# Quantised feed-forward layer: gate before up, 16-bit integer roundings, LayerNorm in the same stage, down products by tokens

**Profile.** How to read it: one execution, slowest core, us unless ns; L and a number is a source line. 1 busy time by engine, 2 the same in 40 slices (tenths; PEclk the granted TensorE clock), 3 DMA queues, 4 the chain that set the end, 5 groups by cost and what they waited for, 6 DMA issues and landing times. The chain is left out here.

```text
span 1723.6 us, 26986 instructions
## 1 busy us (share of the span) xinstructions
PE 1237.2 (72%) x9768; PEld 849.6 (49%) x9768; DVE 1055.3 (61%) x2144; ACT 769.7 (45%) x1459; POOL 879.3 (51%) x1056
## 2 busy tenths in 40 slices
PE   5480066899842999755798957579999774699994
PEld 4230024555532899644455535455555543466653
DVE  4669783899756011064799967738888388444421
ACT  2357005677641445334466646356666441122220
POOL 4200403666621655465466549445665344588885
PEclk9695577899975999876699979889999697799998
DMA  2000000000002788411000000100000003144442
GB/s 82 14 0 0 0 0 8 1 2 2 2 4 81 201 232 226 119 41 39 1 2 2 2 15 1 36 2 2 2 2 2 10 25 125 50 91 95 94 105 24
DMA packets 51795, 74.93 MB, mean 43 GB/s; under 512 B 8170, under 2 KB 31603, under 8 KB 51283
## 3 DMA queue, kind: packets, MB, share of 16 engines
q1 hardware_dynamic: 35858, 55.01, 9.9%
q0 software_dynamic: 15808, 18.24, 6.7%
HBM read 57.09 MB, written 16.12 MB: 42 GB/s over the span
## 5 line engine op out<-in xcount | busy, mean ns | idle before, releaser
L1481 PE MATMUL ps<-topk_up_sb,topk_wu 128*128 128x512 f32 x256 | 116.6, 599 | 0.7 <-ACT topk_up_sb L1380 0.7
L587 POOL TENSOR_TENSOR l3x_prob<-l3x_prob,l3x_rden 128x1232 f32<-128x1232 f32 x32 | 71.9, 2248 | 78.5 <-DVE l3x_rden L720 78.5
L1598 DVE TENSOR_TENSOR sb_xnT<-topk_ga,ps 128x512 f32<-128x512 f32 x64 | 44.0, 687 | 110.3 <-ACT topk_ga L1387 110.3
L587 POOL TENSOR_TENSOR l2x_prob<-l2x_prob,l2x_rden 128x1232 f32<-128x1232 f32 x32 | 71.9, 2247 | 74.8 <-DVE l2x_rden L720 74.8
L1325 POOL DMA_INDIRECT out<-topk_shared,l3f_route_slots x64 | 100.2, 1566 | 17.5 <-issue 16.7
L681 ACT ACTIVATE l3x_pt<-ps 77x512 f32<-77x512 f32 x128 | 72.4, 590 | 71.9 <-PE ps L631 71.9
L1387 ACT ACTIVATE topk_ga<-ps 128x512 f32<-128x512 f32 x64 | 38.3, 599 | 147.9 <-PE ps L1481 147.9
L1984 DVE TENSOR_TENSOR l1f_g_y<-ps,l1f_g_wd 128x256 f32<-128x256 f32 x39 | 16.5, 424 | 141.2 <-PE ps L1940 141.2
L933 PE MATMUL ps<-l0f_gate,l0f_wT 128*128 x48 | 24.3, 659 | 109.0 <-DVE l0f_gate L852 108.9
L587 POOL TENSOR_TENSOR l1x_prob<-l1x_prob,l1x_rden 128x1232 f32<-128x1232 f32 x32 | 71.9, 2248 | 58.3 <-DVE l1x_rden L720 58.3
L681 ACT ACTIVATE l2x_pt<-ps 77x512 f32<-77x512 f32 x128 | 72.5, 590 | 55.2 <-PE ps L631 55.2
(11 more groups left out here) (485 smaller groups left out, 3543.6 us busy)
## 6 DMA issues: line engine op xcount, KB each, us to landing
l1f_g_wd<-l1f_W SPq DMA_DIRECT2D x39, 322.0 KB, 4.0
l1f_g_wu<-l1f_W SPq DMA_DIRECT2D x39, 256.0 KB, 3.7
topk_wu<-l3f_W SPq DMA_DIRECT2D x16, 512.0 KB, 4.3
l1f_y_rows<-l1f_g_y SPq DMA_DIRECT2D x39, 128.0 KB, 4.0
topk_wd<-l3f_W SPq DMA_DIRECT2D x16, 256.0 KB, 2.8
l3f_rows<-l3f_route_own_rows SPq DMA_DIRECT2D x1, 2304.0 KB, 8.0
sb_x<-x SPq DMA_DIRECT2D x1, 2048.0 KB, 7.8
l1f_rows<-l1f_route_own_rows SPq DMA_DIRECT2D x1, 2048.0 KB, 9.5
```

The source lines that it names most:

```text
L587: pool.tensor_tensor(prob[n % 4][:], prob[n % 4][:], rden[n % 2][:].unsqueeze(2).broadcast_to([P, HEADS, KEYS]), ALU.mult).then_inc(normed, 1)
L1481: ins = pe.matmul(ps[:, 2 * (c % 2) + i, :], wu[g % W][:, (i * CX + c) * P:(i * CX + c + 1) * P], xgT[g % 2][:], start=True, stop=True)
L1598: v.tensor_tensor(xh[g % 2][:, c, :], gx[c % 2][:], ps[:, 2 * (c % 2) + 1, :], ALU.mult).then_inc(x_ready, 1)
```

**Starting point.**

| what | value |
|---|---|
| time, median of 3 runs | 1727.63 us |
| the profiled execution's own time | 1725.34 us |
| its span in the trace | 1723.6 us |
| PE (TensorE) busy | 1237.2 us, 72% |
| DVE (VectorE) busy | 1055.3 us, 61% |
| ACT (ScalarE) busy | 769.7 us, 45% |
| POOL (GpSimd) busy | 879.3 us, 51% |

**Task.**

```python
def act_qdq(x):
    qmax = 2.0 ** (ACT_BITS - 1) - 1.0
    scale = jnp.maximum(jnp.max(jnp.abs(x)) / qmax, 1e-12)
    return jnp.clip(jnp.round(x / scale), -qmax - 1.0, qmax) * scale

x = act_qdq(x)                                  # x = _layernorm(x), [32, 128, 128]
up = act_qdq(x @ lpbq_dequant(w_up).T)          # 128 -> 384
gate = act_qdq(x @ lpbq_dequant(w_gate).T)      # 128 -> 384
sig = fixed_qdq_u16(jax.nn.sigmoid(gate))       # round to 1/65536, at most 65535/65536
gate = act_qdq(gate * sig)
o = act_qdq(gate * up)
return o @ lpbq_dequant(w_down).T               # 384 -> 128
...
x = x + jnp.tanh(g_xattn[0]) * _L0_xattn_ref(_layernorm(x, axis=-1), ctx_1024, L0_xattn_W, L0_xattn_b)
x = x + jnp.tanh(g_ffn[0]) * _L0_ffn_ref(_layernorm(x, axis=-1), L0_ffn_w_gate, L0_ffn_w_up, L0_ffn_w_down)
```

**Modification.**

- The separate `layernorm` stage is gone; its work runs inside `quantised_ffn`, and the maximum of `xnT` is taken block by block.
- The weights are loaded and rounded in `concat_linear`, in five VectorE pieces that stand behind its residual additions.
- All gate products come ahead of all up products; both use two groups of three PSUM banks in turn. `up` and `gate` are laid out by blocks of 3 x 512 columns.
- A rounding is one pass with an integer output: 16 bits for gate, for gate times sigmoid and for up, 32 bits for the sigmoid. Products are taken of the whole numbers, and the scales are carried in small columns.
- The first 3 of 8 blocks of the two products are made by GpSimd, which first copies the 16-bit operand to f32.
- The last rounding is one VectorE pass (plus `MAGIC`) and one ScalarE pass (minus `MAGIC`); its scale goes into the factor of the residual addition.
- The down products have the tokens stationary (128 at a time), so their result has tokens on partitions and no transposes follow.

The core of the diff; what it removes stands in the kernel above. The functions are shown in the order of their engines: VectorE, GpSimd, ScalarE, TensorE.

```diff
-def layernorm(nc, t, stage):
...
 def concat_linear(nc, t, d):
...
+            sp.dma_start(wraw[:], d["l0f_W"]).then_inc(weights, 16)
...
+            def quantise_weights(b):
+                if b == 0:
+                    v.wait_ge(weights, 16)
+                    v.tensor_reduce(wscale[:], w3, X, ALU.max, apply_absolute_value=True).then_inc(w_steps, 1)
+                elif b == 1:
+                    v.wait_ge(w_steps, 1)
+                    v.tensor_scalar(wscale[:], wscale[:], 1.0 / 7.0, 1e-12, ALU.mult, ALU.max).then_inc(w_steps, 1)
+                    v.wait_ge(w_steps, 2)
+                    v.reciprocal(winv[:], wscale[:]).then_inc(w_steps, 1)
+                elif b == 2:
+                    v.wait_ge(w_steps, 3)
+                    v.tensor_tensor(w3, w3, winv[:].unsqueeze(2).broadcast_to([P, NW, WB]), ALU.mult).then_inc(w_steps, 1)
+                elif b == 3:
+                    v.wait_ge(w_steps, 4)
+                    v.tensor_scalar(wraw[:], wraw[:], MAGIC, MAGIC, ALU.add, ALU.subtract).then_inc(w_steps, 1)
+                elif b == 4:
+                    v.wait_ge(w_steps, 5)
+                    v.tensor_tensor(w3, w3, wscale[:].unsqueeze(2).broadcast_to([P, NW, WB]), ALU.mult).then_inc(w_steps, 1)
             for b in range(NBLK):
                 add(b)
+                quantise_weights(b)
...
 def quantised_ffn(nc, t, d, gate_at):
...
+    W = C * BLK
+    POOLED = 3
+        norm = Norm(nc, ctx, t, "l0f", s, two_blocks(t["stage"]), ("pool", "pool", "pool", "act"))
...
+        def qg(j):
+            return at(t["xc"][:].bitcast(I16), j) if j < FIRST else at(q_more, j - FIRST)
+        def qu(j):
+            j -= POOLED
+            return at(t["xnT"][:].bitcast(I16), j)
+        def whole(j):
+            return at(gate[:].bitcast(I32), j)
+        def whole_up(j):
+            return at(up[:].bitcast(I32), j)
+        def col(k, i):
+            return qs[:, 6 * k + i:6 * k + i + 1]
...
+            def own_scale(k, n):
+                v.wait_ge(all_max, n)
+                step(v.tensor_scalar(col(k, 2), col(k, 1), 1.0 / QMAX, 1e-12, ALU.mult, ALU.max))
+                v.reciprocal(col(k, 3), col(k, 2)).then_inc(scales, 1)
+            def product_scale(k, n):
+                v.wait_ge(all_max, n)
+                step(v.tensor_scalar(col(k, 2), col(k, 1), col(k, 5), 1e-12, ALU.mult, ALU.max))
+                step(v.reciprocal(col(k, 3), col(k, 2)))
+                v.tensor_tensor(col(k, 3), col(k, 3), col(k, 4), ALU.mult).then_inc(scales, 1)
+            def quantise_x(b):
+                xb = t["xnT"][:, b * BLK:(b + 1) * BLK]
+                step(v.tensor_scalar(xb, xb, col(XS, 3), MAGIC, ALU.mult, ALU.add))
+                v.tensor_scalar(xb, xb, MAGIC, col(XS, 2), ALU.subtract, ALU.mult).then_inc(x_ready, 1)
+            def gate_max(j):
+                v.wait_ge(gate_kept, j + 1)
+                maximum(GATE, j, at(gate, j))
+            def up_max(j):
                 v.wait_ge(up_kept, j + 1)
+                maximum(UP, j, at(up, j))
+            def quantise_gate(j):
+                v.tensor_scalar(qg(j), at(gate, j), col(GATE, 3), None, ALU.mult).then_inc(gate_q, 1)
+            def clip(j):
+                v.wait_ge(sig_whole, j + 1)
+                v.tensor_scalar(at(gate, j), whole(j), 65535.0, None, ALU.min).then_inc(clipped, 1)
+            def times_sigmoid(j):
+                v.wait_ge(sig_whole, j + 1)
+                v.scalar_tensor_tensor(at(gate, j), whole(j), 65535.0, qg(j), ALU.min, ALU.mult).then_inc(h_vec, 1)
+            def h_max(j):
+                if j < POOLED:
+                    v.wait_ge(h_pool, j + 1)
+                else:
+                    v.wait_ge(h_vec, j - POOLED + 1)
+                maximum(H, j, at(gate, j))
+            def quantise_h(j):
+                v.tensor_scalar(qg(j), at(gate, j), col(H, 3), None, ALU.mult).then_inc(h_q, 1)
+            def times_up(j):
+                v.wait_ge(h_q, j + 1)
+                v.wait_ge(up_q, j - POOLED + 1)
+                v.tensor_tensor(at(gate, j), qg(j), qu(j), ALU.mult).then_inc(o_vec, 1)
+            def o_max(j):
+                if j < POOLED:
+                    v.wait_ge(o_pool, j + 1)
+                else:
+                    v.wait_ge(o_vec, j - POOLED + 1)
+                maximum(O, j, at(gate, j))
+            def raise_o(b):
+                v.tensor_scalar(at(gate, b), at(gate, b), col(O, 3), MAGIC, ALU.mult, ALU.add).then_inc(o_raised, 1)
+            def add(b):
+                v.wait_ge(down_made, b + 1)
+                xb = t["x"][:, b * BLK:(b + 1) * BLK]
+                v.scalar_tensor_tensor(xb, ps[:, b % 4, :], col(O, 5), xb, ALU.mult, ALU.add).then_inc(residual, 1)
...
+            for b in range(NBLK):
+                v.wait_ge(norm.kept, b + 1)
+                maximum(XS, b, t["xnT"][:, b * BLK:(b + 1) * BLK])
+            overall(XS, NBLK)
+            own_scale(XS, 1)
+            v.wait_ge(scales, 1)
+            for b in range(NBLK):
+                quantise_x(b)
+            for j in range(NBLK):
+                gate_max(j)
+            overall(GATE, 2 * NBLK)
+            own_scale(GATE, 2)
+            v.wait_ge(scales, 2)
+            for j in range(NBLK):
+                quantise_gate(j)
+            step(v.tensor_scalar(col(H, 4), col(GATE, 2), 1.0 / 65536.0, None, ALU.mult))
+            step(v.tensor_scalar(col(H, 5), col(H, 4), 1.0 / QMAX, None, ALU.mult))
+            up_max(0)
+            for j in range(POOLED):
+                clip(j)
+                if j < POOLED - 1:
+                    up_max(j + 1)
+            for j in range(POOLED, NBLK):
+                times_sigmoid(j)
+                if j < NBLK - 1:
+                    up_max(j)
+                h_max(j)
+            for j in range(POOLED):
+                h_max(j)
+            overall(H, 4 * NBLK - 1)
+            up_max(NBLK - 1)
+            overall(UP, 4 * NBLK)
+            product_scale(H, 3)
+            v.wait_ge(scales, 3)
+            quantise_h(0)
+            own_scale(UP, 4)
+            for j in range(1, NBLK):
+                quantise_h(j)
+            v.wait_ge(scales, 4)
+            step(v.tensor_scalar(col(O, 4), col(H, 2), col(UP, 2), None, ALU.mult))
+            step(v.tensor_scalar(col(O, 5), col(O, 4), 1.0 / QMAX, None, ALU.mult))
+            for j in range(POOLED, NBLK):
+                times_up(j)
+                if j > POOLED:
+                    o_max(j - 1)
+            o_max(NBLK - 1)
+            for j in range(POOLED):
+                o_max(j)
+            overall(O, 5 * NBLK)
+            product_scale(O, 5)
+            v.wait_ge(scales, 5)
+            raise_o(0)
+            step(v.tensor_scalar(col(O, 5), col(O, 2), t["gate"][:, gate_at:gate_at + 1], None, ALU.mult))
+            raise_o(1)
+            for b in range(NBLK):
+                if b + 2 < NBLK:
+                    raise_o(b + 2)
+                add(b)
...
+            everywhere(GATE, 2)
+            for j in range(POOLED):
+                pool.wait_ge(clipped, j + 1)
+                if j >= 1:
+                    pool.wait_ge(h_pool, j)
+                pool.tensor_copy(wide[:], qg(j)).then_inc(widened, 1)
+                pool.wait_ge(widened, j + 1)
+                pool.tensor_tensor(at(gate, j), at(gate, j), wide[:], ALU.mult).then_inc(h_pool, 1)
+            everywhere(H, 3)
+            everywhere(UP, 4)
+            for j in range(POOLED):
+                pool.wait_ge(h_q, j + 1)
+                pool.tensor_copy(at(gate, j), qg(j)).then_inc(widened, 1)
+                pool.wait_ge(widened, POOLED + j + 1)
+                pool.wait_ge(up_wide, j + 1)
+                pool.tensor_tensor(at(gate, j), at(gate, j), at(up, j), ALU.mult).then_inc(o_pool, 1)
+            everywhere(O, 5)
...
+            def keep_gate(j):
+                sc.wait_ge(gate_made, j + 1)
+                sc.activation(at(gate, j), ps[:, 3 * (j % 2):3 * (j % 2) + 3, :], ACT.Copy).then_inc(gate_kept, 1)
+            def keep_up(j):
+                sc.wait_ge(up_made, j + 1)
+                sc.activation(at(up, j), ps[:, 3 * (j % 2):3 * (j % 2) + 3, :], ACT.Copy).then_inc(up_kept, 1)
+            def sigmoid(j):
+                sc.wait_ge(gate_q, j + 1)
+                sc.activation(at(gate, j), qg(j), ACT.Sigmoid, scale=col(GATE, 2)).then_inc(sig_made, 1)
+            def round_sigmoid(j):
+                sc.wait_ge(sig_made, j + 1)
+                sc.activation(whole(j), at(gate, j), ACT.Copy, scale=65536.0).then_inc(sig_whole, 1)
...
+            for j in range(NBLK):
+                keep_gate(j)
+            for j in range(NBLK):
+                keep_up(j)
+                sigmoid(j)
+                round_sigmoid(j)
+            sc.wait_ge(scales, 4)
+            for j in range(NBLK):
+                if j < POOLED:
+                    sc.activation(whole_up(j), at(up, j), ACT.Copy, scale=col(UP, 3)).then_inc(up_whole, 1)
```

(169 more changed lines are left out.)

46 lines of the change are left out of this document (9 added, 37 removed).

**Forecast.** The prediction took the layer as bound by one engine at a time, each of five scales waiting for a maximum over all tokens. 260.7 - 213 = 47 us off the path, 3 taken back for GpSimd, gave 1684 us, range 1669 to 1701.

**After the run.** Faster: a run takes 2.1% less time than it did.

The kernel after took 1692.31 us, the median of 8 runs (1685.7 to 1697.19); the kernel before, on the same chip, 1727.79 us (1726.8 to 1733.0). The ratio is 0.9788, with a 95% interval of 0.9769 to 0.9807: 35.5 us or 2.1% faster. The profiled execution took 1683.6 us, its span is 1681.8 us.

A forecast was written before the change was run, and what follows sets the result against it.

The forecast's parts named there:

- weight rounding would hide in gaps of the stage ahead: Start of the layer: weight rounding moves into idle gaps of the stage ahead; x's first block ready at 67 instead of 77.4 us.
- gate's products stay bound by TensorE: Gate's eight products: bound by TensorE at about 2.6 us each, ending with eviction and maximum near 94 us.
- VectorE's 16-bit output keeps the f32 rate: VectorE's scaling passes: 0.8 us a block at the f32 rate; at a reduction's slower rate some 10 us more return.
- ScalarE needs 4.4 us a block: Up's products beside the sigmoid: ScalarE 4.4 us a block, VectorE 5.0 for the last five, which ends near 137.
- The rival, integer tiles at twice the time: Integer-tile passes on ScalarE and VectorE take twice their f32 time: 75 us, 60 on the path, 1744 us; slower 0.03.
- the scale of gate times sigmoid comes at 144 us: Middle of the layer: after VectorE ends near 137, three maxima of GpSimd's blocks and the scale bring 144 us.
- what GpSimd's share costs: Products on GpSimd: 3 us taken back, since its product seems held up while VectorE makes its two-input pass.
- the last maxima at 179 us: After the scale at 144: rounding h and up (16 us on ScalarE), the products and maxima follow to 179 us.
- Mis-sized: the down products: End of the layer: twelve 128-column products a block, 278 ns each, 3.3 us; eight blocks and the addition end at 213.
- forecast of 47 us less for the layer: Whole layer: last addition ends at 213 instead of 260.7 us, 47 us off the path; 3 taken back for GpSimd.

**Why the prediction was right.**

The forecast was 1684 us within 1669 to 1701; measured were 1692.31 us. The main cause of the gain is the layer's middle: from x's first rounded data to the scale of gate times sigmoid it takes 78.7 us in place of 105.4, and the layer with its LayerNorm 171.4 in place of 217.0 us. Gate's scale no longer waits for up, whose products and maxima now run beside the sigmoid, and a rounding is one VectorE pass, not two. Both were tested alone. With the order put back (up and gate products block by block) gate's scale came 20.5 us later, the layer took 185.0 us and the kernel 14.7 us more than the changed one; with the two roundings in two passes again, the layer took 189.7 us and the kernel 18.7 us more. The two prices don't add up cleanly, since each holds some time in which VectorE stands beside GpSimd. The other parts (LayerNorm in the same stage, weight rounding in the stage ahead, the last rounding shared with ScalarE) are read from rows and weren't undone alone. Step by step, what the forecast had and what came:

- That weight rounding would hide in gaps of the stage ahead, so that x's first block is ready at 67 instead of 77.4 us: measured 67.1, and the stage ahead took no longer (its barrier came at 43.7 us, 44.0 before). This is 10.0 us of the gain, 5.6 of them the weight rounding itself, the rest the maximum and the rounding by blocks.
- That gate's products stay bound by TensorE at 2.6 us a block and their last maximum ends near 94 us: it ended at 93.5.
- That VectorE's 16-bit output keeps the f32 rate and ScalarE needs 4.4 us a block: a rounding of 1536 columns took 1.02 us into 16 bits and 1.01 into f32 (0.95 each, one behind the other), and ScalarE 4.32 us a block. The rival, integer tiles at twice the time, did not come: ScalarE's passes took 1.48 to 1.57 us with them and 1.57 for the f32 pass of the last rounding.
- That the scale of gate times sigmoid comes at 144 us: it came at 145.8.
- **Mis-sized: what GpSimd's share costs.** The forecast had the last maxima at 179 us and added 3 us for GpSimd; they ended at 186.3, which is 7.3 late, or 4.3 after that allowance (1.8 of it had come with the scale before). With all products on VectorE the layer took 164.5 us, 7.3 less, and the kernel 1682.93 us. GpSimd's product and VectorE's two-input product excluded each other; a VectorE product grew from 1.74 to as much as 4.85 us, and ScalarE made six passes for GpSimd's three blocks ahead of the first that VectorE needed. The forecast took the first of these from a GpSimd product that had taken 17.3 us before, but only as GpSimd waiting for VectorE, not the other way round.
- **Mis-sized: the down products.** 34 us were forecast from the last maximum to the end of the last addition, at 278 ns for a product of 128 columns; it took 28.5, at 223 ns (3.34 against 2.68 us a block, 5.3 us over eight). The 278 ns are a misreading of the kernel before: 2.22 us between two additions of the layer ahead, shared among eight products, although four transposes lie in them too. Where that layer has no transposes between two additions they are 1.79 us apart, 224 ns a product, the price that came. This error and the one before it nearly cancel, so the forecast of 47 us less for the layer, 44 with the allowance, came within 2 us of the measured 45.6 for the wrong reasons.
- **Left out: what follows the layer.** The sum took the other stages as unchanged. The projection and the attention behind it took some 3.3 us more in the five traces with the new down products, and not when these alone were put back: then the half clock (1.2 GHz) near the start of the attention lasted 13.7 us again, not 20.5, and the kernel was at 1691.91 us although its layer took 4.8 us longer. Why the clock answers in this way to the form of the products wasn't tested.

What stays open is 3 to 7 us between the gain in the traces (45.6 less 3.3) and that of the medians (35.5 in one session, 39.4 in another). Two traces of the unchanged kernel before differ by 7.5 us behind the layer (1461.8 and 1469.3), and the traced execution after, 1683.6 us, was shorter than each of the 8 timed ones (1685.7 to 1697.19). So a remainder of this size can be the draw of the traces; no run here shows more than that.

**What to carry to other kernels.**

Where every phase waits for a maximum over all data, price the new order engine by engine in blocks: this held to 2 us over 100 us. Before keeping a share of elementwise products on GpSimd, set it to zero once. Here GpSimd's products held up VectorE's two-input products (1.74 us grew to 4.85) and its rounding passes with one input (1.01 to 4.19, where a rounding had two passes), but not its maxima, which kept 1.74 us beside them; the share cost the layer 7.3 us. A price taken as a distance between two rows has to count every instruction between them: the 278 ns above had left out four transposes. A change that TensorE's clock may feel has to be judged over the stages behind it too: 4.8 us gained by the form of the down products were 3.3 us lost in the next two stages.

**What was not expected of the hardware.**

- The first join of the partitions' maxima came late: VectorE had its maximum at 62.3 us, but GpSimd's record starts at 65.33, and VectorE stood for 3.42 us. The next one, in the second row of each of the first two fences below, let VectorE stand for 0.49 us. What stands between is in GpSimd's queue: behind the last pass of LayerNorm it holds a `MODIFY_POOL_CONFIG` at 59.55 us, and the join starts 5.8 us after it. GpSimd's products came late in the same way: with such an instruction at 106.53 and at 148.39 us, right behind the first copy of each group, the first product started 7.0 us after the copy had ended (113.47 and 155.34), and the later ones 0.1 us after theirs. These gaps of 6.8 to 7.2 us stand in all five traces in which GpSimd makes products. So 5.8 to 7.0 us passed between such an instruction and the operation behind it, and VectorE waited for it only where the result was due: before the joins at 143.54 and 186.60 us it stands more than 13 us ahead, and they start within 0.2 us of VectorE's maximum. That this instruction is the cause is read from the rows; no run changed it alone. GpSimd's and VectorE's timelines after, and what the view of the join's line has of the queue:

```profile
65.33 0.38 POOL L928 PARTITION_ALL_REDUCE l0f_qs<-l0f_qs  x1 [5.74 <-issue]
93.78 0.35 POOL L928 PARTITION_ALL_REDUCE l0f_qs<-l0f_qs  x1 [28.07 <-DVE l0f_qs L793]
```

```profile
65.74 0.15 DVE L797 TENSOR_SCALAR l0f_qs<-l0f_qs 128x1 f32<-128x1 f32 x1 [3.42 <-POOL l0f_qs L928]
...
94.16 0.15 DVE L797 TENSOR_SCALAR l0f_qs<-l0f_qs 128x1 f32<-128x1 f32 x1 [0.49 <-POOL l0f_qs L928]
```

```profile
L928 POOLq MODIFY_POOL_CONFIG  x6: 1/9/12, 59.5 to 173.2; - x6
```

- A stage of unchanged code can depend on the kind of product that ended the stage ahead: half clock for 13.7 us of the attention in three traces, for 20.5 us in five.
